# Where TensorE forms the row sums of a block in a two-layer graph kernel

### What does this kernel compute?

```python
def _L1_gnn_ref(x, adj_a, adj_b, W_sa, a_sa, W_gcnb, b_gcnb, Wa, ba, Wb, bb):
    type_sum_a = adj_a @ x
    attn_a = sigmoid(concatenate([type_sum_a, x], axis=1) @ Wa.T + ba)   # attn_b alike
    h = x @ W_sa
    scores = (h @ a_sa[0, :Hd])[:, None] + (h @ a_sa[0, Hd:])[None, :]
    e = where(adj_a != 0, exp(-leaky_relu(scores, 0.01)), 0.0)
    attn = e / (sum(e, axis=1, keepdims=True) + 1e-05)
    x_a = attn @ h
    x_b = adj_b @ (x @ W_gcnb) + b_gcnb
    return sigmoid(attn_a * x_a + attn_b * x_b)
# x: (4096, 256), adj_a = adj_b = adj: (4096, 4096), all float32
deg = maximum((adj != 0).sum(-1), 1.0)
x = _layernorm(x + _L0_gnn_ref(x, adj, deg[..., None], W0, b0))
x = _layernorm(x + _L1_gnn_ref(x, adj, adj, ...))
```

### Which lines change?

TensorE's `row_sums` of block p + 1 stood in front of the last step of that block. It now stands in front of the second step of the block after it, and for the last block behind its last step. In the tail VectorE's `low_parts` and `sums` change places.

```diff
@@ VectorE, tail
             low(NB * NT, 0)
+            low_parts(NB - 1)
             sums(NB - 1)
-            low_parts(NB - 1)
@@ TensorE, first block
             for k in range(NT):
-                if k == NT - 1:
-                    row_sums(0)
                 step(k, k, 16 * (k // ROUND) + 16, k == 0, k == NT - 1, None)
@@ TensorE, block_steps(p)
                 for k in range(NT):
-                    if k == NT - 1:
-                        row_sums(p + 1)
+                    if k == 1:
+                        row_sums(p)
                     step(n0 + k, k, c0 + 16 * (k // ROUND) + 16, k == 0, k == NT - 1, p)
@@ TensorE, tail
             block_steps(0)
             with pe.Fori(1, NB - 1) as p:
                 block_steps(p)
+            row_sums(NB - 1)
             for t in range(TPB):
                 weights(NB - 1, (NB - 1) * TPB + t, t, qE_last)
```

### Where does the old version spend its time?

One profiled execution on the slowest core, in us unless ns is written; L12 is line 12 of the kernel. 1 busy time (PEld: TensorE's weight loads), 2 busy tenths in 40 slices (PEclk: granted clock), 3 DMA queues, 4 the chain that ended last, 5 costly groups with the idle time before them and its releaser, 6 DMA issues. The chain is left out here.

```text
span 1013.8 us, 18517 instructions
## 1 busy us (share of the span) xinstructions
PE 958.4 (95%) x4490; PEld 788.4 (78%) x4490; DVE 863.2 (85%) x1702; ACT 692.1 (68%) x1266; POOL 498.8 (49%) x547
## 2 busy tenths in 40 slices
PE   4899999999998899999999999999999999999993
PEld 3678888888886678888788788778878878878873
DVE  5498889888886977799899979979979988997986
ACT  6767766676652578777777777777677777777751
POOL 1233322332231467566656566656565665656661
PEclk9999999999999999999999999999999999999997
DMA  9999998989853244433363334233332434333421
GB/s 334 321 343 325 343 275 265 281 268 277 265 178 125 82 144 166 177 141 134 109 224 103 137 109 145 98 123 130 127 111 100 143 109 140 99 127 121 139 69 51
DMA packets 54039, 176.33 MB, mean 174 GB/s; under 512 B 6354, under 2 KB 20466, under 8 KB 45170
## 3 DMA queue, kind: packets, MB, share of 16 engines
q1 hardware_dynamic: 54002, 175.94, 51.7%
HBM read 159.12 MB, written 16.79 MB: 174 GB/s over the span
## 5 line engine op out<-in xcount | busy, mean ns | idle before, releaser
L513 POOL TENSOR_TENSOR acc<-acc,em 128x512 f32<-128x512 f32 x184 | 272.2, 1479 | 180.7 <-DVE w L940 82.4
L1084 PE MATMUL bank<-X,af 128*128 128x512 f32 x1024 | 261.0, 404 | 5.1 <-DVE X L728 4.4
L886 DVE TENSOR_TENSOR elo<-em,ehi 128x512 fp32r<-128x512 f32 x256 | 259.2, 1012 | 0.0
L877 DVE SCALAR_TENSOR_TENSOR em<-bank,qsr,af 128x512 f32<-128x512 f32 x256 | 190.6, 745 | 67.4 <-ACT bank L639 64.3
L1084 PEld LDWEIGHTS bank<-X,af 128*128 128x128 f32 x1024 | 187.9, 191 | 43.1 <-issue 5.1
L639 ACT ACTIVATE bank<-slB,nsr 128x512 f32 (+1 forms) x256 | 175.1, 684 | 56.2 <-DVE em L877 54.1
L635 ACT ACTIVATE af<-adjw 128x512 fp32r (+1 forms) x256 | 161.0, 629 | 73.3 <-PE bank L1171 63.2
L1170 PE MATMUL bank<-af,xs 128*128 128x512 f32 x512 | 203.7, 398 | 3.6 <-ACT af L635 2.3
L1181 PE MATMUL bank<-ehi,xs 128*128 128x512 f32 x512 | 203.9, 398 | 3.3 <-ACT ehi L648 2.5
L1182 PE MATMUL bank<-ehi,xs 128*128 128x512 f32 x512 | 202.5, 396 | 0.0
L1171 PE MATMUL bank<-af,xs 128*128 128x512 f32 x512 | 201.8, 394 | 0.0
(11 more groups left out here) (97 smaller groups left out, 1044.3 us busy)
## 6 DMA issues: line engine op xcount, KB each, us to landing
raw<-in_adj_dram SPq DMA_DIRECT2D x128, 512.0 KB, 5.0
xs<-x_parts SPq DMA_DIRECT2D x64, 1024.0 KB, 4.8
x_parts<-x1p SPq DMA_DIRECT2D x32, 256.0 KB, 5.7
xe<-x_parts SPq DMA_DIRECT2D x32, 256.0 KB, 3.5
X_in<-in_x_dram SPq DMA_DIRECT2D x8, 512.0 KB, 8.7
xres<-in_x_dram SPq DMA_DIRECT2D x32, 128.0 KB, 4.0
adj_spill<-adjw SPq DMA_DIRECT2D x2, 2048.0 KB, 8.3
adjw<-adj_spill SPq DMA_DIRECT2D x2, 2048.0 KB, 10.6
```

The source lines that it names most:

```text
L513: pool.tensor_tensor(acc[:, :], acc[:, :], em[:, k % EM_SLOTS, :], ALU.add).then_inc(s_rs, 1)
L877: dve.scalar_tensor_tensor(out=em[:, k % EM_SLOTS, :], in0=e1x[:, :], scalar=qsr[:, col:col + 1], in1=af[:, k % AF_SLOTS, :].bitcast(F32), ...
L886: dve.tensor_tensor(elo[:, (k - 1) % EH_SLOTS, :], em[:, (k - 1) % EM_SLOTS, :], ehi[:, (k - 1) % EH_SLOTS, :].bitcast(F32), ALU.subtract) ...
L1084: ins = pe.matmul(bank[i][:, :], af0[:, unit, j * P:(j + 1) * P], X[:, unit * JU + j, :], start=(unit == 0 and j == 0), stop=(unit == UNIT ...
```

### How fast was the old version?

| | |
|---|---|
| time, median of 3 runs | 1014.35 us (1014.28 to 1019.2) |
| the profiled execution's own time | 1015.56 us |
| its span in the profile | 1013.8 us |
| TensorE (PE) busy | 958.4 us, 95% |
| VectorE (DVE) busy | 863.2 us, 85% |
| ScalarE (ACT) busy | 692.1 us, 68% |
| GpSimd (POOL) busy | 498.8 us, 49% |
| mean granted TensorE clock | 0.98 |
| row sums (L1194) | 64 matmuls, from 409.0 to 987.9 us |

### What was expected?

TensorE was taken to bound the attention stage. Inner boundaries +4 us, tail -2.2 us and first boundary -1.2 us summed to about +0.6 us, giving 1015 us, range 1008 to 1020 us.

### Faster or slower?

New time over old: 1.0118, so slower.

| | before | after |
|---|---|---|
| time, median of 4 runs each | 1016.56 us (1014.28 to 1019.2) | 1027.02 us (1024.7 to 1031.56) |
| ratio of after to before | | 1.0118, 95% interval 1.0093 to 1.0144 |
| the profiled execution's own time | 1015.56 us | 1027.89 us |
| its span in the profile | 1013.8 us | 1026.1 us |
| mean granted TensorE clock | 0.980 | 0.974 |

The kernel became 1.2% slower by the ratio of the runs; the medians lie 10.5 us apart and the two profiled spans 12.3 us. No engine has more work, as two lines of the page after show: TensorE is busy for 4.6 us more than before with the same 4490 matmuls, VectorE for 0.4 us less.

A forecast was written before the change was run, and what follows sets the result against it.

The forecast's parts named there:

- term for the boundaries between blocks: Six inner block boundaries: the change was to cost 0 to +1.2 us at each, together about +4 us.
- The first step of a block does not move: Inner boundaries: the ScalarE-VectorE chain sets when TensorE's first step starts, so an earlier last step only lengthens the wait there.
- The estimate of +0.9 us for each boundary: Inner boundaries: the row sums are paid again behind the wait in front of the first step, +0.9 us at such a boundary.
- The low clock: Boundaries at low clock: the step after may start some 0.7 us earlier, but almost 3 us idle brings a dip too.
- The first boundary: Boundary behind block 0, free of epilogues: a gain of perhaps 1.2 us.
- The tail: Last block: the row sums fit into TensorE's idle time for otE_lo, so 1.3 + 0.9 = 2.2 us comes off.
- The other side that was named: Most boundaries: low clock caused by the old wait vanishes with it, returning 1.6 us each; about 1004 us; faster by over 0.5%: 0.15.

### Why was the prediction wrong?

It said 1015 us, between 1008 and 1020 us, with 0.17 for slower by over 0.5%; the kernel took 1027 us. Its reading of what sets a block's first step held, and its term for the boundaries between blocks was mis-sized: it put +4 us there, and they cost 13.2 us.

**Main cause.** Moving TensorE's row sums behind the block boundary took away a wait of 1.1 us per block that gained nothing at the boundary, since a later wait covered it, and left one idle stretch of 2.9 us there. A boundary is counted here from the start of a block's last step but one, step 30, to the start of the next block's third step, step 2; six of the seven, all but that behind block 0, are the inner ones. Over these six the change cost 13.2 us in the two profiled executions, of which two parts are shown. The place of the row sums is one: in two kernels whose idle time was filled with matmuls on constant operands, the boundaries took 5.6 us more with the row sums behind the first step than with them in front of it. The clock is the other, and the larger: filling the 2.9 us with such matmuls, whose results nobody reads, took 9.8 us off the boundaries of the changed kernel. In the kernel before the low clock had cost 2.2 us there (78.79 us against 76.63 us with row sums ahead of the first step, the gap filled and no low clock), so the change added 7.6 us by it. 5.6 + 7.6 = 13.2 us. With the row sums in front of the first step and the rest of the gap filled, the kernel took 1011.8 us, where the kernel before took 1018.9 us on the same chip.

**The first step of a block does not move: right.** It was forecast that ScalarE and VectorE set its start. Before, it started 7.65 and 7.66 us after step 30 at the two inner boundaries at full clock, and 7.8 to 8.4 us after it at the four where the low clock delayed TensorE. After, it was 7.66 to 7.68 us at all six, and with the row sums moved in front of it or the idle time filled it stayed at 7.65 to 7.68 us. The estimate of +0.9 us for each boundary, from the row sums paid behind that point, measured 0.93 us.

**The low clock: the step that failed.** The prediction said of the step behind a boundary at the low clock that it "may start some 0.7 us earlier; but TensorE now idles almost 3 us at a stretch, and I expect a dip there as well", and put a boundary at 0 to +1.2 us, +4 us for six. The 0.7 us were there (boundary 6: 8.32 us after step 30 before, 7.67 us after). The dip came too, but 0 to +1.2 us a boundary left no room for what it cost: 9.8 us over the six boundaries, where the low clock had cost 2.2 us before. The traces show two differences. First, where it falls. Before, the granted clock was low mostly during the last step of the block, which has some slack: at full clock TensorE waited another 0.6 to 0.7 us for `otA_lo` behind it. At four boundaries the low clock delayed step 2 by only 0.3 to 1.0 us. After, the last step runs at full clock, and the low clock falls on the first step, the row sums and the second step, behind which TensorE has no wait: it cost 1.2 to 1.3 us at three boundaries, and 3.0 to 3.1 us at two, where it lasted twice as long. Second, how often: one boundary was clear of it, where before it was two. Measured, an inner boundary cost 0.6 to 4.0 us, 2.2 us on average.

The Trainium skill says in "TensorE: Matmul & The Clock Gate", section "What's actually happening", that the throttled clock is the default state and that activity releases it. The trace agrees: in the changed kernel 3 us with one matmul in them were followed by a granted clock of 0.50, as were five of its six idle stretches of this length, and with 20 small matmuls in them such a stretch was followed by 1.00, at all six.

**The first boundary: mis-sized, small.** A gain of 1.2 us was forecast, from the 1.1 us wait that the others had. TensorE had 7 of these waits for 8 blocks, and block 0, with no epilogue among its steps, had none: 10.72 us before, 10.70 us after. With the row sums directly in front of the next block's first step it took 10.02 us, which neither place of this change reached.

**The tail: right.** 2.2 us less was forecast, as the last block's row sums would fit into TensorE's idle time for `otE_lo`. That wait fell from 1.76 to 0.98 us, and the tail from the last block's step 30 on took 2.5 us less between the two traces, and 2.6 us less with this part of the change alone.

**The other side that was named missed as well.** It had the low clock caused by the old wait and gone with it, for 1004 us. With the wait gone the low clock came at five inner boundaries instead of four. It also could not have given back 1.6 us at most of them, as it had cost 0.3 to 1.0 us at each.

### What carries over to other kernels?

Taking away a wait that a later wait covers gains nothing, and the work beside it is free for as long as it stays ahead of the covered point: before moving work off one wait, look for the next point that another engine pins, and keep the work in front of it. Then add up how long TensorE will stand still in one piece, and price the low clock by the steps that it will fall on (here a second step of 3.84 us instead of 2.4 us), not by what it costs where it falls now. If such a gap can't be closed, a few matmuls on constant operands in it can pay: here 12 at each inner boundary, with the row sums in front of them, made the kernel 0.7% faster than the one before. The tail's part of the change alone had made it 0.5% faster, so most of that gain is not theirs.

### What did the runs show of the hardware?

- A gap of 2.9 us in front of otherwise dense matmuls was followed by a granted clock of 0.50 at five of six boundaries; a gap of 2.0 us behind eight one-column matmuls, with the row sums in front of the first step, at all six. With 2.6 us of 256-column matmuls in the gap, or with the row sums and 1.7 us of them, it stayed at 1.00 at all six, in both kernels.
- In the changed kernel the fall came after TensorE had started again, not in the gap, at all five boundaries: at one it resumed at 664.28 us, and the granted clock was 1.00 until 665 us and 0.50 from 666 us on.
- Eight one-column matmuls in the gap did not prevent the low clock: with them there and no other matmuls, the boundaries lost 8.8 us (85.42 - 76.63) by it, against 9.8 us with the gap empty.
- At the granted clock of 0.50 the one-column matmuls slow down too: the eight took 1.70 us against 0.94 to 1.05 us.
